# Attention on one core: another engine copies the output, another order of ScalarE's copies and exponentials, and narrower blocks for the row sums

## The chip, the cores and the metric

The kernel runs on one core of a Trainium2 chip. The metric is the device time of one execution in microseconds (us). The time before is the median of three runs.

## The reference

```python
g = _gn(x)                              # x: (8, 32, 32, 768); 32 groups, eps 1e-5
qkv = g @ qkv_w.T + qkv_b               # 12 heads of 64; L = 1024 tokens per image
bias = rel_h_attn[..., :, None] + rel_w_attn[..., None, :]     # q @ rel_pos tables, per head
scores = einsum('bnqd,bnkd->bnqk', q, k) * 64 ** -0.5 + bias   # (8, 12, 1024, 1024)
attn = softmax(scores, axis=-1)
out = einsum('bnqk,bnkd->bnqd', attn, v)
return x + (out @ proj_w.T + proj_b)
```

All is float32.

## The kernel before

Three phases follow each other: `project_qkv` (group norm and the projections, scratch in HBM), `attend` (the attention), `project_out`. The change lies in `attend`.

`attend` works through 48 *pairs* n (8 images times 6 pairs of heads). The two heads of a pair are e = 0 and 1. Every engine has a program of its own, written out by hand in the order in which it shall run, and waits on semaphores; nothing is reordered by a scheduler. Pairs 0 to 2 and 45 to 47 are written out, the others are two pairs per turn of a hardware loop.

A pair has eight *steps* kb, one for each block of 128 keys. TensorE (PE) makes, for each head, the transposed scores of the step in PSUM tile `ps_s` (three products of two 512-column halves: `q_hi`·`k_hi`, `q_lo`·`k_hi`, and `q_max`·`k_lo`, which adds the negated row maximum). ScalarE (ACT) takes the exponential of it into `prob` (`exp(n, kb, e)`, 128x1024). One step later TensorE multiplies `prob` with `v` and accumulates in `ps_o` (`values(n, kb)`: four float32 matmuls with 64-column weights; head 0 writes partitions 0 to 63, head 1 partitions 64 to 127). GpSimd (POOL) adds the `prob` tiles up in `prob_sum`. The scores of the next step can only start in a head's `ps_s` when that head's exponential has read it.

Into the first two steps of pair n, its *head*, falls work for other pairs:

- **Chunks.** The relative-position rows of pair n+2 are made in four chunks c0 to c3 by `offsets` (two matmuls into `aux`), and ScalarE copies each chunk from `aux` to `offs` in two activations (`copy_offs`, 64x512 each). `aux` has two halves of 512 columns, which the chunks use in turn: c2 waits until c0 is copied, c3 until c0 and c1 are.
- **Output of pair n-1.** Its last `values` run in step 0. `ps_o` is copied to `raw` (`copy_output`), and `values(n, 0)` in step 1 waits for that copy (`raw_out`) before it overwrites `ps_o`.
- **Row sums of pair n-1.** `denominators(n-1)` at the end of step 1 sums `prob_sum` over the partitions by a matmul with a matrix of ones, into `aux`; it waits for all four chunk copies (`offs_out`), because it overwrites `aux`. ScalarE copies the sums to `den` (`copy_denominators`), and from there they go through HBM to VectorE's reciprocal and back as `rec`.
- VectorE (DVE) multiplies `raw` by `rec` for pair n-2 (`normalise`), and splits `rel` rows for pair n+1 (`split_rel`). From step 2 on it reduces the row maxima of pair n+1 from tiles that TensorE makes in `aux` between the scores; the first of these tiles waits for the copy of the row sums (`den_out`).

TensorE's order at a head is: step 0 of the scores with chunk c0, the last `values` of pair n-1 and chunks c1 and c2 between them; then step 1: scores of head 0, chunk c3, scores of head 1, `values(n, 0)`, `denominators(n-1)`; then step 2.

Of the kernel before, what the change touches and what calls it, by code (L numbers as in the profile page):

```python
# [31 lines left out]
P = 128  # L32
B, HS, WS, C = 8, 32, 32, 768
T = HS * WS
HALF = T // 2
NH, D = 12, 64
NPAIR = NH // 2
NIT = B * NPAIR
# [335 lines left out]
def attend(nc, qk_hi, qk_lo, v_pairs, rel_tables, one_hots, identity, rel_scratch, den_scratch, rec_scratch, o_pairs,  # L374
# [6 lines left out]
    with ExitStack() as ctx:  # L381
# [16 lines left out]
        prob = sb("prob", [P, 2, SLOTS, T], F32)  # L398
        prob_sum = sb("prob_sum", [P, 2, T], F32)
        raw = sb("raw", [P, T], F32)  # L400
        den = sb("den", [P, T], F32)
        den_cols = sb("den_cols", [P, 2 * T // P], F32)
        rec_cols = sb("rec_cols", [P, 2 * T // P], F32)
        rec = sb("rec", [P, T], F32)
# [78 lines left out]
        def _(sp):  # L483
# [48 lines left out]
            def reshape_denominators(n):  # L532


                sp.wait_ge(den_out, n + 1)
                sp.dma_start(den_scratch, den[0:P:D, :]).then_inc(den_stored, 16)
                sp.wait_ge(den_stored, 16 * (n + 1))
                sp.dma_start(den_cols[:, :], den_scratch.rearrange("e (p j) -> (e p) j", j=2 * T // P)).then_inc(den_in, 16)
                sp.wait_ge(rec_small, n + 1)
                sp.dma_start(rec_scratch.rearrange("e (p j) -> (e p) j", j=2 * T // P), rec_cols[:, :]).then_inc(rec_stored, 16)  # L540
                if positive(n):
                    sp.wait_ge(o_done, n)
                sp.wait_ge(rec_stored, 16 * (n + 1))
                for e in range(2):
                    src = bass.AP(rec_scratch.tensor, e * T, [[0, D], [1, T]])
                    sp.dma_start(rec[own[e], :], src).then_inc(rec_in, 16)
# [91 lines left out]
        @block.scalar  # L638
        def _(act):
            act.wait_ge(tables_in, 16 * 4)  # L640
            nc.scalar.activation(table_hi[:, :], offs[:, 0, 0:P], ACT.Identity).then_inc(table_hi_done, 1)
            act.wait_ge(tables_done, 1)

            def copy_offs(n, chunks=range(4)):
                for c in chunks:
                    e, half = c // 2, c % 2
                    act.wait_ge(offs_done, 4 * n + c + 1)
                    if half == 0 and positive(n):
                        act.wait_ge(offs_stored, 32 * n)
                    cols = slice(half * HALF, (half + 1) * HALF)  # L650
                    nc.scalar.activation(offs[own[0], e, cols], aux[own[0], cols], ACT.Identity).then_inc(offs_out, 1)

                    nc.scalar.activation(offs[own[1], e, :].rearrange("p (w h) -> p h w", h=HS)[:, half * HS // 2:(half + 1) * HS // 2, :],
                                         aux[own[1], cols].rearrange("p (h w) -> p h w", w=WS), ACT.Identity).then_inc(offs_out, 1)

            def rel_high(n, s):

                act.wait_ge(rel_in, 64 * (n + 1))
                for axis in range(2):
                    raw_rows, high, _ = rel_rows(n, s, 1, axis)  # L660
                    nc.scalar.activation(high, raw_rows, ACT.Identity).then_inc(rel_hi_done[1], 1)  # L661

            def copy_q(n, s):
                act.wait_ge(hi_in, 16 * 4 * (n + 1))
                for e in range(2):
                    nc.scalar.activation(q_max[s][own[e], e, :], words(q_hi[s][own[e], e, :]), ACT.Identity).then_inc(q_copied, 1)

            def copy_output(n):
                act.wait_ge(pv_done, KB * (n + 1))
                if positive(n):  # L670
                    act.wait_ge(o_done, n)
                nc.scalar.activation(raw[:, :], ps_o[:, :], ACT.Identity).then_inc(raw_out, 1)

            def copy_denominators(n):
                act.wait_ge(den_done, n + 1)
                if positive(n):
                    act.wait_ge(den_stored, 16 * n)
                nc.scalar.activation(den[:, :], aux[:, :], ACT.Identity).then_inc(den_out, 1)

            copy_offs(0)  # L680
            act.wait_ge(consts_in, 16 * 3)
            for s in range(2):
                for e in range(2):
                    nc.scalar.activation(k_hi[s][own[1 - e], e, :], raw[own[1 - e], :], ACT.Identity).then_inc(one_hots_out, 1)
            copy_offs(1)
            rel_high(0, 0)
            copy_q(0, 0)

            def exp(n, kb, e):
                act.wait_ge(s_done, SCORES * n + 2 * kb + e + 1)  # L690

                if positive(KB * n + kb - SLOTS + 1):
                    act.wait_ge(pv_done, KB * n + kb - SLOTS + 1)
                    summed = max(kb - SLOTS, 1) if kb >= SLOTS else kb - SLOTS + 1
                    act.wait_ge(sums[e], (KB - 1) * n + summed)
                nc.scalar.activation(prob[:, e, kb % SLOTS, :], ps_s[:, e, :], ACT.Exp).then_inc(exp_done, 1)  # L696

            def pair(n, s):
                for kb in range(KB):
                    for e in range(2):  # L700
                        if kb == 0 and before(n, NIT - 2):
                            copy_offs(n + 2, (e,))
                        exp(n, kb, e)
                    if kb == 0 and positive(n):
                        copy_output(n - 1)
                    if kb == 0 and before(n, NIT - 2):
                        copy_offs(n + 2, (2, 3))
                    if kb == 1 and positive(n):
                        copy_denominators(n - 1)
                    if kb == 2 and before(n, NIT - 1):  # L710
                        rel_high(n + 1, 1 - s)
                    if kb == 3 and before(n, NIT - 1):
                        copy_q(n + 1, 1 - s)
                    if kb == 5 and isinstance(n, int):
                        k = wp_part[n]
                        act.wait_ge(wp_in, 16 * (k + 1))
                        nc.scalar.activation(wp_hi[:, k, :], wp_raw[:, :], ACT.Identity).then_inc(wp_hi_done, 1)
            pairs(act, pair)
            copy_output(NIT - 1)

        @block.vector
        def _(dve):
# [35 lines left out]
            def invert_denominators(n):  # L758
# [2 lines left out]
                    dve.wait_ge(rec_stored, 16 * n)  # L761
                nc.vector.reciprocal(rec_cols[:, :], den_cols[:, :]).then_inc(rec_small, 1)

            def normalise(n):

                dve.wait_ge(rec_in, 32 * (n + 1))
                dve.wait_ge(raw_out, n + 1)
                if positive(n):
                    dve.wait_ge(o_stored, 16 * n)
                nc.vector.tensor_tensor(o[:, :], raw[:, :], rec[:, :], ALU.mult).then_inc(o_done, 1)  # L770
# [8 lines left out]
            def pair(n, s):  # L779

                if positive(n - 1):
                    normalise(n - 2)
                if before(n, NIT - 1):
                    split_rel(n + 1, 1 - s)
                for kb in range(1, KB):
                    tiles = range(FIRST_TILE[kb], FIRST_TILE[kb] + PER_STEP[kb]) if before(n, NIT - 1) else ()

                    for t in tiles:
                        row_max(n + 1, t)
                    if kb == 4 and positive(n):  # L790
                        invert_denominators(n - 1)
                    if kb == 6 and isinstance(n, int):
                        k = wp_part[n]
                        dve.wait_ge(wp_hi_done, k + 1)
                        nc.vector.tensor_tensor(wp_lo[:, k, :], wp_raw[:, :], words(wp_hi[:, k, :]),
                                                ALU.subtract).then_inc(wp_lo_done, 1)
                if before(n, NIT - 1):
                    negate_max(n + 1)
            pairs(dve, pair)
            normalise(NIT - 2)  # L800

            dve.wait_ge(den_done, NIT)
            dve.wait_ge(o_done, NIT - 1)
# [7 lines left out]
        def _(pe):  # L811
# [70 lines left out]
            def denominators(n):  # L882

                if before(n, NIT - 3):
                    pe.wait_ge(offs_out, 8 * (n + 4))
                if before(n, NIT - 1):
                    pe.wait_ge(max_t_done, n + 2)
                for e in range(2):
                    pe.wait_ge(sums[e], (KB - 1) * (n + 1))
                for half in range(2):  # L890
                    for e in range(2):
                        cols = slice(half * HALF, (half + 1) * HALF)
                        mm = nc.tensor.matmul(aux[own[e], cols], ones[:, :], prob_sum[:, e, cols], start=True, stop=True)  # L893
                mm.then_inc(den_done, 1)

            pe.wait_ge(tables_done, 1)
# [251 lines left out]
```

## Time and profile before

| | |
|---|---|
| median of 3 runs | 4185.65 us (4184.6 to 4186.35) |
| the profiled execution: time, span | 4185.69 us, 4183.6 us |
| busy share of the span: PE, PE weight loads, VectorE, ScalarE, GpSimd | 96%, 67%, 46%, 42%, 45% |

The attention takes the time from about 1227 to 3770 us. Busy shares are means over the three phases, and a matmul's end is modelled, so a busy TensorE is not one at its peak. In the rows below "idle before" is the time in which an engine did nothing ahead of an instruction, with what ended it. "PEld" are TensorE's weight loads.

### The profile page before, as it was taken

The page shows a single profiled execution, that of the slowest core. Times are in us where ns is not written, and L with a number is a line of the kernel's source. Part 1 is how long each engine was busy: PE and PEld are TensorE (multiplying, and loading weights), DVE is VectorE, ACT ScalarE, POOL GpSimd, SP SyncE. Part 2 cuts the span into 40 slices and gives each one's busy share as a digit, 9 for nine tenths or more (in the row PEclk, how much of TensorE's full clock was granted, in tenths as well). Part 3 has the DMA queues.
Part 4 walks back from the last instruction along what each step waited for, and adds up shares of the span by engine and source line. Part 5 has one row for each costly group of instructions (what it writes and reads, how often), then busy time and mean ns, then how long its engine had stood idle before and what let it go on. Part 6 is the DMA issues. An engine that isn't in the chain of part 4 may idle for free. (4 is left out here: it accounts for less than half of the span.)

```text
span 4183.6 us, 54140 instructions
## 1 busy us (share of the span) xinstructions
PE 4031.9 (96%) x17552; PEld 2782.6 (67%) x17552; DVE 1918.8 (46%) x2504; ACT 1761.9 (42%) x1908; POOL 1878.7 (45%) x782
## 2 busy tenths in 40 slices
PE   6999999999978999999999999999999999998999
PEld 5889898888965555555555555555555555546887
DVE  5222213222116655555555555555555555643332
ACT  3212112121125555555555555555555555541111
POOL 1000000000005777777777777777777777770000
PEclk9999999999988999999999999999999999998999
DMA  5333423423245544444444444454455444425554
GB/s 199 133 117 122 147 102 136 143 100 140 100 129 130 124 122 121 121 121 121 121 121 121 121 121 124 124 126 124 124 124 123 123 123 121 115 59 184 198 191 155
DMA packets 446019, 540.51 MB, mean 129 GB/s; under 512 B 237871, under 2 KB 288047, under 8 KB 444813
## 3 DMA queue, kind: packets, MB, share of 16 engines
q1 hardware_dynamic: 445964, 539.79, 45.1%
q8 instruction: 34, 0.56, 0.1%
q14 instruction: 21, 0.16, 0.0%
HBM read 312.02 MB, written 227.26 MB: 129 GB/s over the span
## 5 line engine op out<-in xcount | busy, mean ns | idle before, releaser
L746 DVE TENSOR_REDUCE half_max<-aux 128x1 f32<-128x512 f32 x1504 | 1011.5, 688 | 924.2 <-PE aux L843 904.3
L634 POOL TENSOR_TENSOR prob_sum<-prob_sum,prob 128x1024 f32<-128x1024 f32 x576 | 1380.6, 2430 | 20.8 <-POOL q_lo L476 18.4
L696 ACT ACTIVATE prob<-ps_s 128x1024 f32<-128x1024 f32 x768 | 782.4, 1026 | 827.8 <-PE ps_s L867 793.9
L878 PE MATMUL ps_o<-prob,v 128*64 128x512 f32 x3072 | 743.6, 605 | 0.0
L843 PE MATMUL aux<-k_hi,q_hi 128*128 128x512 f32 x1504 | 579.1, 410 | 3.9 <-DVE half_max L746 3.9
L609 POOL MEMSET offs<- 128x128 f32 x1 | 0.2, 205 | 1197.7 <-POOLq L66 1197.7
L867 PE MATMUL ps_s<-q_hi,k_hi 128*128 128x512 f32 x1536 | 500.6, 407 | 17.7 <-ACT prob L696 17.7
L631 POOL TENSOR_TENSOR prob_sum<-prob 128x1024 f32<-128x1024 f32 x96 | 227.4, 2389 | 593.7 <-PE aux L893 563.7
L867 PE MATMUL ps_s<-q_max,k_lo 128*128 128x512 f32 x1536 | 481.4, 395 | 0.0
L867 PE MATMUL ps_s<-q_lo,k_hi 128*128 128x512 f32 x1536 | 478.3, 392 | 0.0
L346 PE MATMUL ps_qkv<-x_hi,w_hi 128*128 128x512 f32 x1152 | 450.1, 391 | 9.2 <-issue 9.2
L346 PE MATMUL ps_qkv<-x_lo,w_hi 128*128 128x512 f32 x1152 | 449.3, 390 | 0.0
L346 PE MATMUL ps_qkv<-x_hi,w_lo 128*128 128x512 f32 x1152 | 449.3, 390 | 0.0
L843 PEld LDWEIGHTS aux<-k_hi,q_hi 128*128 128x128 f32 x1504 | 263.6, 187 | 250.8 <-issue 190.7
L878 PEld LDWEIGHTS ps_o<-prob,v 128*64 128x64 f32 x3072 | 186.3, 136 | 354.2 <-issue 351.7
L867 PEld LDWEIGHTS ps_s<-q_hi,k_hi 128*128 128x128 f32 x1536 | 276.4, 190 | 145.7 <-ACT prob L696 94.6
L205 ACT ACTIVATE out_slots<-ps_qkv,bias 128x512 fp32r<-128x512 f32 x192 | 132.1, 688 | 569.4 <-PE ps_qkv L346 569.3
L304 DVE SCALAR_TENSOR_TENSOR out_slots<-ps_qkv,bias,out_slots 128x512 fp32r<-128x512 f32 x192 | 143.0, 748 | 493.2 <-ACT out_slots L205 493.2
L867 PEld LDWEIGHTS ps_s<-q_max,k_lo 128*128 128x128 f32 x1536 | 284.7, 188 | 96.1 <-issue 36.5
L867 PEld LDWEIGHTS ps_s<-q_lo,k_hi 128*128 128x128 f32 x1536 | 288.8, 188 | 67.4
L476 POOL TENSOR_TENSOR q_lo<-rel,q_hi 32x1024 fp32r<-32x1024 f32 x96 | 254.3, 2649 | 49.3 <-ACT q_hi L661 28.6
L356 PE MATMUL ps_qkv<-w_hi,x_hi 128*128 128x384 f32 x768 | 257.4, 335 | 1.0 <-DVE w_lo L241 1.0
(82 smaller groups left out, 4677.2 us busy)
## 6 DMA issues: line engine op xcount, KB each, us to landing
rel_d<-offs SPq DMA_DIRECT2D x96, 512.0 KB, 2.9
q_hi_d<-out_slots SPq DMA_DIRECT2D x96, 256.0 KB, 2.1
q_lo_d<-out_slots SPq DMA_DIRECT2D x96, 256.0 KB, 2.3
k_hi_d<-out_slots SPq DMA_DIRECT2D x96, 256.0 KB, 2.1
k_lo_d<-out_slots SPq DMA_DIRECT2D x96, 256.0 KB, 2.3
v_d<-out_slots SPq DMA_DIRECT2D x128, 192.0 KB, 2.1
qp<-q_hi_d SPq DMA_DIRECT2D x48, 512.0 KB, 6.3
qp<-q_lo_d SPq DMA_DIRECT2D x48, 512.0 KB, 7.9
```

Source lines behind the costliest of these rows:

```text
L205: nc.scalar.activation(out_hi[:, s, :].bitcast(F32R), ps[:, g % BANKS, :], ACT.Identity, bias=bias[:, g:g + 1]).then_inc(hi_out, 1)
L304: nc.vector.scalar_tensor_tensor(out_lo[:, s, :].bitcast(F32R), ps[:, g % BANKS, :], bias[:, g:g + 1], out_hi[:, s, :], ALU.add, ALU.subtr ...
L346: last_mm = nc.tensor.matmul(out, w[:, k, cols], x[:, h, k, :], start=(k == 0 and j == 0), stop=(k == CB - 1 and j == 2))
L356: last_mm = nc.tensor.matmul(out, x[:, h, k, toks], w[:, k, cols], start=(k == 0 and j == 0), stop=(k == CB - 1 and j == 2))
L476: engine.tensor_tensor(low, raw_rows, words(high), ALU.subtract).then_inc(rel_lo_done[e], 1)
L631: nc.gpsimd.tensor_tensor(prob_sum[:, e, :], prob[:, e, 0, :], prob[:, e, 1, :], ALU.add).then_inc(sums[e], 1)
L634: nc.gpsimd.tensor_tensor(prob_sum[:, e, :], prob_sum[:, e, :], prob[:, e, kb % SLOTS, :], ALU.add).then_inc(sums[e], 1)
L696: nc.scalar.activation(prob[:, e, kb % SLOTS, :], ps_s[:, e, :], ACT.Exp).then_inc(exp_done, 1)
L746: nc.vector.reduce_max(half_max[:, t:t + 1], aux[:, (t % 2) * HALF:(t % 2 + 1) * HALF], AX_X).then_inc(max_done, 1)
L843: mm = nc.tensor.matmul(aux[:, half * HALF:(half + 1) * HALF], q_hi[s][:, e, qb * P:(qb + 1) * P], k_hi[s][:, e, half * HALF:(half + 1) * ...
L867: mm = nc.tensor.matmul(ps_s[:, e, cols], k[s][:, e, keys], q[s][:, e, cols], start=(j == 0), stop=(j == 2))
L878: mm = nc.tensor.matmul(ps_o[own[e], cols], v[s][:, kb, own[e]], prob[:, e, kb % SLOTS, cols], start=(kb == 0), stop=(kb == KB - 1))
```

## The change

VectorE makes `copy_output`, behind `normalise` and ahead of `split_rel`. ScalarE makes both exponentials of step 0 with only chunk c0 ahead of them, then c1 and c2, then both exponentials of step 1, then c3. The row sums of all pairs but the last are four matmuls with 32-column weights, one for each head and half, each with a block of 32 partitions of its own in the first 512 columns of `aux`; the copy of them and its way through HBM follow that form.

```diff
-                sp.dma_start(den_scratch, den[0:P:D, :]).then_inc(den_stored, 16)
+                sp.dma_start(den_scratch.rearrange("e (h t) -> (e h) t", h=2), den[0:P:QUAD, :]).then_inc(den_stored, 16)
...
-                nc.scalar.activation(den[:, :], aux[:, :], ACT.Identity).then_inc(den_out, 1)
+                nc.scalar.activation(den[:, :], aux[:, 0:HALF], ACT.Identity).then_inc(den_out, 1)
...
-                        if kb == 0 and before(n, NIT - 2):
-                            copy_offs(n + 2, (e,))
+                        if kb == 0 and e == 0 and before(n, NIT - 2):
+                            copy_offs(n + 2, (0,))
                         exp(n, kb, e)
-                    if kb == 0 and positive(n):
-                        copy_output(n - 1)
                     if kb == 0 and before(n, NIT - 2):
-                        copy_offs(n + 2, (2, 3))
+                        copy_offs(n + 2, (1, 2))
+                    if kb == 1 and before(n, NIT - 2):
+                        copy_offs(n + 2, (3,))
                     if kb == 1 and positive(n):
                         copy_denominators(n - 1)
...
+            def copy_output(n):
+                dve.wait_ge(pv_done, KB * (n + 1))
+                if positive(n):
+                    dve.wait_ge(o_done, n)
+                nc.vector.tensor_copy(raw[:, :], ps_o[:, :]).then_inc(raw_out, 1)
...
                     normalise(n - 2)
+                if positive(n):
+                    copy_output(n - 1)
...
+                    for g in range(4):
+                        cols = slice(g % 2 * HALF, (g % 2 + 1) * HALF)
+                        mm = nc.tensor.matmul(aux[g * QUAD:(g + 1) * QUAD, 0:HALF], ones[:, 0:QUAD], prob_sum[:, g // 2, cols],
+                                              start=True, stop=True)
```

ScalarE's rows at the head of a written-out pair, before; they begin with the exponential of head 0 in step 0, behind the two copies of c0. `prob` rows are exponentials, each pair of `offs` rows copies one chunk.

```order
L696 ACTIVATE prob<-ps_s 128x1024 [waits sum0,pv_done,s_done]
L651 ACTIVATE offs<-aux 64x512 [waits offs_done]
L653 ACTIVATE offs<-aux 64x16x32
L696 ACTIVATE prob<-ps_s 128x1024 [waits sum1,pv_done,s_done]
L672 ACTIVATE raw<-ps_o 128x1024 [waits o_done,pv_done]
L651 ACTIVATE offs<-aux 64x512 [waits offs_stored,offs_done]
L653 ACTIVATE offs<-aux 64x16x32
L651 ACTIVATE offs<-aux 64x512 [waits offs_done]
L653 ACTIVATE offs<-aux 64x16x32
L696 ACTIVATE prob<-ps_s 128x1024 [waits sum0,pv_done,s_done]
L696 ACTIVATE prob<-ps_s 128x1024 [waits sum1,pv_done,s_done]
L678 ACTIVATE den<-aux 128x1024 [waits den_stored,den_done]
```

The same place of the changed kernel:

```order
L691 ACTIVATE prob<-ps_s 128x1024 [waits sum0,pv_done,s_done]
L691 ACTIVATE prob<-ps_s 128x1024 [waits sum1,pv_done,s_done]
L652 ACTIVATE offs<-aux 64x512 [waits offs_done]
L654 ACTIVATE offs<-aux 64x16x32
L652 ACTIVATE offs<-aux 64x512 [waits offs_stored,offs_done]
L654 ACTIVATE offs<-aux 64x16x32
L691 ACTIVATE prob<-ps_s 128x1024 [waits sum0,pv_done,s_done]
L691 ACTIVATE prob<-ps_s 128x1024 [waits sum1,pv_done,s_done]
L652 ACTIVATE offs<-aux 64x512 [waits offs_done]
L654 ACTIVATE offs<-aux 64x16x32
L673 ACTIVATE den<-aux 128x512 [waits den_stored,den_done]
```

The copy of the output is gone; c1 stands behind the second exponential, and c3 behind all four.

TensorE's rows in step 1, in the loop, before, from chunk c3 (`aux<-qp`) over the scores of head 1 to the row sums (`aux<-prob_sum,ones`) and the first scores of step 2:

```order
L825 MATMUL aux<-qp,table_hi 128x512 [waits offs_out,qp_in]
L826 MATMUL aux<-qp,table_lo 128x512
L867 MATMUL ps_s<-q_hi,k_hi 128x512 [waits exp_done]
L867 MATMUL ps_s<-q_hi,k_hi 128x512
L867 MATMUL ps_s<-q_lo,k_hi 128x512 x2
L867 MATMUL ps_s<-q_max,k_lo 128x512 x2
L878 MATMUL ps_o<-prob,v 64x512 [waits exp_done,raw_out]
L878 MATMUL ps_o<-prob,v 64x512 x3
L893 MATMUL aux<-prob_sum,ones 64x512 [waits sum0,sum1,max_t_done,offs_out]
L893 MATMUL aux<-prob_sum,ones 64x512 x3
L867 MATMUL ps_s<-q_hi,k_hi 128x512 [waits exp_done]
```

The end of this stretch in the changed kernel, from `values` on:

```order
L881 MATMUL ps_o<-prob,v 64x512 [waits exp_done,raw_out]
L881 MATMUL ps_o<-prob,v 64x512 x3
L902 MATMUL aux<-prob_sum,ones 32x512 [waits sum0,sum1,max_t_done,offs_out]
L902 MATMUL aux<-prob_sum,ones 32x512 x3
L870 MATMUL ps_s<-q_hi,k_hi 128x512 [waits exp_done]
```

TensorE's order and its waits are the same; only the width of the row sums' blocks is another.

## Rows read from the trace of the kernel before

**Rows 1.** Windows, one pair's rest: busy PE, PEld, DVE, ACT, POOL, granted clock, DMA.

```profile
1817.03:1853.40 36.37, 36.37 (x155) 21.91 (x154) 21.88 (x34) 18.65 (x17) 35.25 (x15) 1.00 0.50 117
```

**Rows 2.** Waits of PE: us in total, times, longest us.

```profile
PE aux L893 <- ACT offs L653: 34.5, 45, 0.8
```

**Rows 3.** Timeline of PE at one head: start, us, instruction, idle before.

```profile
1807.65 0.62 PE L867 MATMUL ps_s<-q_max,k_lo 128*128 128x512 f32 x2
...
1809.81 0.50 PE L825 MATMUL aux<-qp,table_hi 128*128 128x512 f32 x1
1810.15 0.40 PE L826 MATMUL aux<-qp,table_lo 128*128 128x512 f32 x1
1810.86 0.73 PE L867 MATMUL ps_s<-q_hi,k_hi 128*128 128x512 f32 x2 [0.32 <-ACT prob L696]
1811.43 0.62 PE L867 MATMUL ps_s<-q_lo,k_hi 128*128 128x512 f32 x2
1811.89 0.62 PE L867 MATMUL ps_s<-q_max,k_lo 128*128 128x512 f32 x2
1812.44 1.94 PE L878 MATMUL ps_o<-prob,v 128*64 128x512 f32 x8
1815.16 1.94 PE L893 MATMUL aux<-prob_sum,ones 128*64 128x512 f32 x8 [0.78 <-ACT offs L653]
1817.03 0.73 PE L867 MATMUL ps_s<-q_hi,k_hi 128*128 128x512 f32 x2
```

**Rows 4.** Timeline of ACT at the same head.

```profile
1807.09 1.03 ACT L696 ACTIVATE prob<-ps_s 128x1024 f32<-128x1024 f32 x1 [0.93 <-PE ps_s L867]
1808.02 0.58 ACT L651 ACTIVATE offs<-aux 64x512 f32<-64x512 f32 x1
...
1809.78 1.03 ACT L696 ACTIVATE prob<-ps_s 128x1024 f32<-128x1024 f32 x1
1810.70 1.02 ACT L672 ACTIVATE raw<-ps_o 128x1024 f32<-128x1024 f32 x1
1811.61 0.58 ACT L651 ACTIVATE offs<-aux 64x512 f32<-64x512 f32 x1
...
1813.27 0.59 ACT L651 ACTIVATE offs<-aux 64x512 f32<-64x512 f32 x1
...
1814.94 1.94 ACT L696 ACTIVATE prob<-ps_s 128x1024 f32<-128x1024 f32 x2
...
1818.87 1.03 ACT L696 ACTIVATE prob<-ps_s 128x1024 f32<-128x1024 f32 x1 [0.71 <-PE ps_s L867]
```

**Rows 5.** Timeline of PE later in the pair: head 1's last scores of a step.

```profile
1838.52 0.62 PE L867 MATMUL ps_s<-q_max,k_lo 128*128 128x512 f32 x2
```

**Rows 6.** Timeline of ACT: the exponential that reads them.

```profile
1839.19 1.02 ACT L696 ACTIVATE prob<-ps_s 128x1024 f32<-128x1024 f32 x1 [0.71 <-PE ps_s L867]
```

**Rows 7.** Timeline of the weight loads inside the row sums at 1815.16.

```profile
1815.61 0.17 PEld L893 LDWEIGHTS aux<-prob_sum,ones 128*64 128x64 f32 x2 [0.26 <-issue]
1816.04 0.17 PEld L893 LDWEIGHTS aux<-prob_sum,ones 128*64 128x64 f32 x2 [0.26 <-issue]
```

**Rows 8.** Timeline of DVE at the same head.

```profile
1802.29 1.22 DVE L770 TENSOR_TENSOR o<-raw,rec 128x1024 f32<-128x1024 f32 x1
...
1819.40 2.06 DVE L746 TENSOR_REDUCE half_max<-aux 128x1 f32<-128x512 f32 x3 [8.62 <-PE aux L843]
```

**Rows 9.** Tile raw: ns min/median/max, first and last start in us.

```profile
L770 DVE TENSOR_TENSOR o<-raw,rec x47: 1211/3070/3530, 1388.3 to 3745.7; 128x1024 f32<-128x1024 f32 x47
```

**Rows 10.** Tile half_max: VectorE reading 128x1024 from PSUM.

```profile
L775 DVE TENSOR_REDUCE half_max<-ps_s x16: 1211/1221/1225, 1261.5 to 1280.9; 128x2 f32<-128x1024 f32 x16
```

**Rows 11.** Timeline of PE in pair 46, whose head has no chunks.

```profile
3672.31 1.89 PE L893 MATMUL aux<-prob_sum,ones 128*64 128x512 f32 x8
3674.12 0.73 PE L867 MATMUL ps_s<-q_hi,k_hi 128*128 128x512 f32 x2
```

**Rows 12.** Timeline of PE: the last pair's row sums.

```profile
3758.39 3.68 PE L893 MATMUL aux<-prob_sum,ones 128*64 128x512 f32 x8 [3.97 <-POOL prob_sum L634]
```

More of the change, by code:

```diff
@@ L35 @@
 HALF = T // 2
+QUAD = P // 4
 NH, D = 12, 64
@@ L400, in attend @@
         raw = sb("raw", [P, T], F32)
-        den = sb("den", [P, T], F32)
+        den = sb("den", [P, HALF], F32)
         den_cols = sb("den_cols", [P, 2 * T // P], F32)
@@ L666, in copy_q @@
                     nc.scalar.activation(q_max[s][own[e], e, :], words(q_hi[s][own[e], e, :]), ACT.Identity).then_inc(q_copied, 1)
[L668 to L672, printed above, removed]
             def copy_denominators(n):
@@ L718, in _ @@
             pairs(act, pair)
-            copy_output(NIT - 1)
         @block.vector
@@ L800, in _ @@
             normalise(NIT - 2)
+            copy_output(NIT - 1)
             dve.wait_ge(den_done, NIT)
@@ L889, in denominators @@
                     pe.wait_ge(sums[e], (KB - 1) * (n + 1))
[L890 to L893, printed above, removed]
+                if isinstance(n, int) and n == NIT - 1:
+                    for half in range(2):
+                        for e in range(2):
+                            cols = slice(half * HALF, (half + 1) * HALF)
+                            mm = nc.tensor.matmul(aux[own[e], cols], ones[:, :], prob_sum[:, e, cols], start=True, stop=True)
+                else:
+                    for g in range(4):
+                        cols = slice(g % 2 * HALF, (g % 2 + 1) * HALF)
+                        mm = nc.tensor.matmul(aux[g * QUAD:(g + 1) * QUAD, 0:HALF], ones[:, 0:QUAD], prob_sum[:, g // 2, cols],
+                                              start=True, stop=True)
                 mm.then_inc(den_done, 1)
```

## The prediction

> **What bounds the kernel now.** I read the table of times first, then the windows, then the list of what TensorE waited for, then the timelines of TensorE and ScalarE at one pair's head, and last VectorE's. From step 2 of a pair to the next pair's head TensorE is busy for all of 36.37 us at a granted clock of 1.00, the upper of its two levels [rows 1]: nothing that ScalarE or VectorE does there can shorten a pair. Idle time lies in the head. In 45 of the 48 pairs the row sums wait for the last chunk copy, 0.78 us each, 34.5 us in all [rows 2, 3], and head 1's scores of step 1 wait 0.32 us for their exponential [rows 3]. So a pair's length is decided by when the row sums start and how long they take; everything behind them follows at TensorE's pace. I forecast the moment at which step 2 starts, 1817.03 in the pair shown [rows 3].
>
> What sets that moment is ScalarE. From 1807.09 to 1814.92 (exp, c1, exp, output copy, c2, c3) each of its activations starts as the one before it ends [rows 4]; c3's second copy ends just before the exponential at 1814.94, and the sums start at 1815.16.
>
> **The change, step by step, at this head.**
>
> *The second exponential comes first.* Its scores' last group starts at 1807.65 [rows 3]. Where ScalarE was free, an exponential started 0.67 us after such a group (1838.52 to 1839.19) [rows 5, 6]. So it starts at 1808.32, behind the first exponential's end at 1808.12, instead of 1809.78: 1.46 us sooner.
>
> *c1 comes later.* A copy starts 0.93 us after the exponential ahead of it (1807.09 to 1808.02) [rows 4]: c1 at 1809.25 instead of 1808.02. TensorE's chunk c3 began 1.79 us after c1's start (1808.02 to 1809.81) [rows 3, 4], so it begins at 1811.04 instead of 1809.81. Behind c3 on TensorE, in order, are head 1's scores. A group of two matmuls behind a stop takes 0.57 us to the next group (1810.86 to 1811.43), and c3 (1809.81, 1810.15) will be such a group, so unhindered they start at 1811.61 instead of 1810.86. The wait that the earlier exponential removes (0.32) is thus replaced by a longer one for c1, and head 1's scores and `values` come 0.75 us later: `values` at 1813.19, busy to 1815.13.
>
> *ScalarE's chain to c3.* c2 starts 1.76 us after c1 (as 1808.02 to 1809.78), at 1811.01; the first exponential of step 1 is 1.66 us later (as c2 to c3, 1811.61 to 1813.27), at 1812.67; each exponential takes 0.92 to the next start (1809.78 to 1810.70), so the second is at 1813.59 and c3 at 1814.51 [rows 4]. The second exponential's scores do not hold it: their last group moves from 1811.89 to 1812.64, plus 0.67 is 1813.31. The sums started 1.89 us after c3's first copy (1813.27 to 1815.16) [rows 3, 4]: now 1816.40, which is 1.24 us later. The output copy left this chain (0.91 us, 1810.70 to 1811.61), but two exponentials entered it ahead of c3 (1.84), and the start moves from 1809.78 less to the net of these.
>
> *The row sums get shorter.* They take 1.87 us to the next scores (1815.16 to 1817.03) [rows 3]. Their eight records run in four beats of two; the loads inside are 0.43 us apart (1815.61, 1816.04) [rows 7], one beat. With four blocks the eight records make two beats of four if four stream at once as two do now: 0.86 less, 1.01 us. Step 2 then starts at 1817.41 instead of 1817.03: **+0.38 us per pair**, 45 times, +17.1.
>
> *Pairs 46 and 47* have no chunks; there the sums follow `values` without idle time, 3672.31 to 3674.12 [rows 11], and the two beats are a gain: 2 x 0.86 = -1.7. The last pair's own sums keep the old form. Pair 0 has no row sums ahead of it; I leave it at nothing.
>
> *What costs nothing.* The copy on VectorE has no row. It is bounded by ScalarE's 1.02 [rows 4] and VectorE's slowest 128x1024 operation, 3.53 [rows 9]; I take 1.22, its read of 128x1024 from PSUM [rows 10]. It can start when `values` of pair n-1 are done, before the exponential at 1807.09, and `normalise` ahead of it is over by then even at its slowest (1802.29 + 3.53) [rows 8, 9]. `values(n, 0)` needs it at 1813.19: 6.1 us of cover, more than either bound. Behind it `split_rel` starts later by the copy, and VectorE idles 8.62 us before the first row maximum at 1819.40 [rows 8]. If this cover were gone, `values` would wait. The copy of the sums reads half as many columns; behind it the next exponential had waited 0.71 us for TensorE anyway [rows 4]. On SP's queue the two stores of the chunks wait for c1 and c3, 1.2 us longer, and behind them stand the low-half loads for pair n+1, its `v` and the sums' store; those loads are used a pair later and the sums' way ends in the next pair, tens of us on.
>
> The sum: 4185.69 (this execution; the median is 4185.65) + 17.1 - 1.7 = **4201.1 us**, +0.37%.
>
> *The bounds.* c1 took 1.76 us to the next start, c2 1.66 [rows 4]. If c1 takes as little in its new place, each pair is 0.10 us shorter: 0.28 x 45 - 1.7, 4196.6. The four-block sums lie between 1.01 (four at once, the most that four blocks allow) and 1.87 (no overlap beyond two), which is +0.38 to +1.24 per pair; I take the first, since two blocks overlap fully in rows 7. With a quarter of the 0.86 lost (my choice for the forecast's own upper end) a pair is +0.60, and the time 4211.
>
> How far four blocks overlap is where the Trainium skill speaks against the two beats: "TensorE: Matmul & The Clock Gate", Measured speedup vs the span model, gives 2.38 times for three 32-column blocks, 79% of full overlap. As an estimate from that page, the 3.44 us of the eight records alone become 1.09 instead of 0.86, a pair +0.61, and the sum 4212; no row here has three or four blocks, and the forecast's own range takes none of its ends from the page.
>
> **Rivals.**
>
> *The saving shows in full (faster).* If c3's copy were not later, the sums would start at 1815.16 and each of 47 pairs would gain 0.86: 4145 us. For it speaks that the chain loses the 0.91 of the output copy; against it that two exponentials stand ahead of c3 in the new order. It decides at c3's first copy: up to 1814.13 (1813.27 + 0.86) a pair does not get longer; I work out 1814.51.
>
> *No change that can be told.* About 0.2%, 8.4 us, is what a measurement of this kernel can tell from no change. c3 starting between 1813.98 and 1814.35 gives within that. ScalarE's five links would have to be 0.16 to 0.53 us shorter in all; their spacing in rows 4 leaves 0.10.
>
> *The blocks overlap less.* With half of the saving lost a pair is +0.81: 4221. With all of it lost (two at a time, as now) the later start costs 1.24 x 45: 4241. For it speaks that no row shows four blocks, against it the full overlap of two [rows 7].
>
> *TensorE's clock falls.* The head gets two idle stretches on TensorE of about 1.2 us each or a little more (before c3, before the sums). After 3.97 us idle the same sums took 3.68 us instead of 1.94, the lower level [rows 12]. If the sums ran so in 45 pairs, another 1.0 us each: 4246. Against it: the present stops of 0.78 leave the clock at 1.00 next to them [rows 1, 3].
>
> **How the numbers follow.** Forecast 0.64 (its own range is 4197 to 4211), half of the overlap lost 0.09, all of it 0.05, the clock 0.02: slower 0.80. No change 0.12. Faster 0.08. The likeliest is 4201. The range runs from 4180, inside the no-change case, to 4228, above the half-lost one; it leaves out the full saving (0.08) below, and all overlap lost and the clock (0.07) above, and part of the no-change case.
>
> **What would show it.** Right: head 1's scores of step 1 wait for a chunk copy instead of an exponential; ScalarE without idle time from the second exponential to c3's end; the sums' wait for `offs` grows from 0.78 to about 1.3 us, and their own length falls to about 1.0; step 2 starts about 10.3 us after the first exponential instead of 9.9 (1807.09 to 1817.03). Wrong: sums that start before 1815.8 on this pair's clock, sums of 1.9 us, a granted clock below 1.00 in the heads, or `values` waiting for VectorE's copy.

## The result and the profile after

The changed kernel took 4199.67 us, the median of 9 runs (4195.66 to 4201.53), beside 4186.23 of 9 runs of the kernel before: 1.0032 times, with a 95% interval of 1.0022 to 1.0043. The forecast was 4201. The execution profiled below took 4200.51 us, 14.8 more than the one profiled before.

The first line of the page of the changed kernel, and from its list of waits those of TensorE (engine, tile, line, releaser: us in all, times, longest us):

```profile
span 4198.4 us, 54182 instructions
```

```profile
PE aux L902 <- ACT offs L654: 64.3, 45, 1.5
PE aux L828 <- ACT offs L654: 54.9, 51, 1.4
...
PE ps_s L870 <- ACT prob L691: 2.7, 4, 1.1
```

L902 are the row sums, L828 the chunks. The sums' wait for the chunk copies has grown from 34.5 to 64.3 us [rows 2], 1.43 a pair in the same 45 pairs, and chunk c3 has a wait of its own. That of the scores for an exponential is left in four places; before, it stood in fifty:

```profile
PE ps_s L867 <- ACT prob L696: 17.7, 50, 1.1
```

TensorE's timeline at the head of the pair that was shown for before. All of it is 5.33 us later in the execution, mostly since earlier pairs took longer; less that, the times of the two traces can be compared.

```profile
1813.50 0.73 PE L870 MATMUL ps_s<-q_hi,k_hi 128*128 128x512 f32 x2
...
1814.53 0.63 PE L870 MATMUL ps_s<-q_max,k_lo 128*128 128x512 f32 x2
1816.26 0.51 PE L828 MATMUL aux<-qp,table_hi 128*128 128x512 f32 x1 [1.10 <-ACT offs L654]
1816.61 0.40 PE L829 MATMUL aux<-qp,table_lo 128*128 128x512 f32 x1
1816.84 0.62 PE L870 MATMUL ps_s<-q_hi,k_hi 128*128 128x512 f32 x2
...
1818.30 1.94 PE L881 MATMUL ps_o<-prob,v 128*64 128x512 f32 x8
1821.68 1.06 PE L902 MATMUL aux<-prob_sum,ones 128*32 128x512 f32 x8 [1.44 <-ACT offs L654]
1822.68 0.73 PE L870 MATMUL ps_s<-q_hi,k_hi 128*128 128x512 f32 x2
```

The order of work is that of [rows 3], but the idle 0.32 ahead of head 1's scores has become 1.10 ahead of c3 (L828), and the 0.78 ahead of the sums 1.44. The eight records of the sums (L902) take 1.00 to the next scores instead of 1.87.

ScalarE's timeline there:

```profile
1812.42 1.03 ACT L691 ACTIVATE prob<-ps_s 128x1024 f32<-128x1024 f32 x1 [0.96 <-PE ps_s L870]
1813.64 1.03 ACT L691 ACTIVATE prob<-ps_s 128x1024 f32<-128x1024 f32 x1 [0.19 <-PE ps_s L870]
1814.56 0.58 ACT L652 ACTIVATE offs<-aux 64x512 f32<-64x512 f32 x1
1815.16 1.05 ACT L654 ACTIVATE offs<-aux 64x512 f32<-64x512 f32 x1
1816.23 0.59 ACT L652 ACTIVATE offs<-aux 64x512 f32<-64x512 f32 x1
1816.85 1.11 ACT L654 ACTIVATE offs<-aux 64x512 f32<-64x512 f32 x1
1817.99 1.94 ACT L691 ACTIVATE prob<-ps_s 128x1024 f32<-128x1024 f32 x2
1819.81 0.58 ACT L652 ACTIVATE offs<-aux 64x512 f32<-64x512 f32 x1
1820.42 1.02 ACT L654 ACTIVATE offs<-aux 64x512 f32<-64x512 f32 x1
1822.80 0.60 ACT L673 ACTIVATE den<-aux 128x512 f32<-128x512 f32 x1 [1.36 <-PE aux L902]
```

From the second exponential at 1813.64 to the end of c3's copy no row has idle time in brackets: ScalarE is one unbroken chain, and TensorE's sums start 0.24 us after c3's second copy ends (1820.42 + 1.02), the same distance as before. In [rows 4] c3's copy came ahead of the exponentials of step 1, here it stands behind them.

The windows of the stretch from step 2 to the next pair's head (from:to, us, busy us and instructions of PE, PEld, DVE, ACT, POOL, granted clock, DMA share, GB/s):

```profile
1822.68:1859.02 36.34, 36.34 (x156) 21.88 (x153) 21.86 (x34) 18.20 (x17) 35.20 (x15) 1.00 0.52 126
```

TensorE is busy throughout, as in [rows 1]: what a head loses is not made up. Read from the start of the transposes of the row maxima, a mark that opens every head, to step 2, the 42 loop pairs have heads of 15.64 us instead of 15.29 in the mean, and 36.37 instead of 36.35 behind them. The line of these transposes (records, duration min/median/max, first and last start), after and then before:

```profile
L852 PE MATMUL aux<-ident,mx x48: 328/329/472, 1282.7 to 3729.2; 128*128 128x128 f32 x48
```

```profile
L849 PE MATMUL aux<-ident,mx x48: 329/329/473, 1282.4 to 3711.2; 128*128 128x128 f32 x48
```

The 47 pairs between the first and the last mark take 2446.5 us, 17.7 more than 2428.8.

### The profile page after: what moved, and what is told of

Its sections match the earlier page's. It is cut to its first block and busy times, and to the rows that moved or that the text cites. A ratio compares the mean times of both kernels' runs of the same rounds, so it can differ in the third digit from the quotient of the medians.

```text
span 4198.4 us, 54182 instructions
## 1 busy us (share of the span) xinstructions
PE 3980.2 (95%) x17552; PEld 2768.6 (66%) x17552; DVE 1957.0 (47%) x2552; ACT 1695.8 (40%) x1860; POOL 1872.5 (45%) x782
```

## The experiments

The theory: ScalarE's order sets the start of the row sums. An exponential that stands ahead of c3's copy puts that copy later by its 0.92 us, and from the end of `values` on TensorE waits for it. Moving the output copy and narrowing the sums are each a gain by itself, and the order costs more than both bring. The rivals: one of those two parts costs time by itself; TensorE's stop at c3, ahead of head 1's scores, is the cause; the stops make the clock fall. Each kernel ran 4 times beside 7 runs of the kernel before (medians 4185.73 for the first four kernels, 4186.7 for the others).

**e1: the changed kernel with ScalarE's old order.**

```diff
-                        if kb == 0 and e == 0 and before(n, NIT - 2):
-                            copy_offs(n + 2, (0,))
+                        if kb == 0 and before(n, NIT - 2):
+                            copy_offs(n + 2, (e,))
...
-                        copy_offs(n + 2, (1, 2))
-                    if kb == 1 and before(n, NIT - 2):
-                        copy_offs(n + 2, (3,))
+                        copy_offs(n + 2, (2, 3))
```

> The changed kernel with ScalarE's old order (c0, exponential, c1, exponential, c2, c3, two exponentials); VectorE's copy and the 32-column blocks stay. If ScalarE's chain up to c3's copy sets the start of the row sums, the chain is now 0.91 us shorter than before: c3's first copy at 1812.36 on the clock of the pair shown, the sums at 1814.3 to 1814.4 (then the end of values holds them), step 2 at 1815.35 instead of 1817.03: 1.68 us less in 45 pairs, 1.7 in pairs 46 and 47, so 4109 us. If the new order is what helps and the blocks or VectorE's copy are what costs, it is slower than the changed kernel, over 4200.

Measured: 4106.24 us, 0.9811 times (0.9794 to 0.9827). TensorE's timeline at the same pair:

```profile
1795.58 0.50 PE L826 MATMUL aux<-qp,table_hi 128*128 128x512 f32 x1
...
1796.64 0.73 PE L868 MATMUL ps_s<-q_hi,k_hi 128*128 128x512 f32 x2 [0.32 <-ACT prob L691]
...
1798.22 1.94 PE L879 MATMUL ps_o<-prob,v 128*64 128x512 f32 x8
1800.13 1.06 PE L900 MATMUL aux<-prob_sum,ones 128*32 128x512 f32 x8
1801.13 0.73 PE L868 MATMUL ps_s<-q_hi,k_hi 128*128 128x512 f32 x2
```

Neither c3 nor the sums (L900) has idle time: the sums follow `values`, and heads are 13.61 us long. The two other parts cost nothing and bring 80 us; undoing ScalarE's order alone is worth 93.

**e2: that order alone, on the kernel before.** ScalarE still copies the output, behind the second exponential, and the sums have 64 columns.

```diff
-                        if kb == 0 and before(n, NIT - 2):
-                            copy_offs(n + 2, (e,))
+                        if kb == 0 and e == 0 and before(n, NIT - 2):
+                            copy_offs(n + 2, (0,))
...
-                        copy_offs(n + 2, (2, 3))
+                        copy_offs(n + 2, (1, 2))
+                    if kb == 1 and before(n, NIT - 2):
+                        copy_offs(n + 2, (3,))
```

> The kernel before with ScalarE's new order alone; ScalarE still copies the output (behind the second exponential) and the row sums are 64 columns wide. If the chain to c3 sets the sums, both the output copy and the two exponentials stand ahead of c3: c3's first copy at 1815.41, sums at 1817.28, step 2 at 1819.15: 2.12 us more in 45 pairs, 4281 us. If exponentials that come first are a gain by themselves (the 0.32 us that head 1's scores waited), it is 14 us faster than before, 4172.

Measured: 4299.18 us, 1.0273 times (1.0256 to 1.0290), 18 more than expected. TensorE's waits, and its timeline at one head:

```profile
PE aux L827 <- ACT offs L653: 94.9, 51, 2.3
...
PE aux L895 <- ACT offs L653: 37.2, 41, 1.4
```

```profile
1561.56 0.50 PE L827 MATMUL aux<-qp,table_hi 128*128 128x512 f32 x1 [2.00 <-ACT offs L653]
...
1562.15 1.05 PE L869 MATMUL ps_s<-q_hi,k_hi 128*128 128x512 f32 x2
1563.00 1.05 PE L869 MATMUL ps_s<-q_lo,k_hi 128*128 128x512 f32 x2
```

With the output copy in the chain as well, c3 (L827) waits 2.00. Behind that stop groups of two scores start 0.85 apart, where in the changed kernel they are 0.46 apart (1816.84, 1817.30): this is the lower level of the clock. The windows of two heads, one without and one with such a fall (the clock is the third number from the end):

```profile
1497.70:1515.10 17.40, 13.96 (x59) 7.30 (x57) 8.70 (x6) 11.24 (x13) 3.02 (x2) 1.00 0.42 117
1551.40:1569.60 18.20, 15.56 (x60) 8.12 (x58) 8.31 (x6) 11.31 (x13) 3.12 (x2) 0.91 0.40 113
```

At a clock of 1.00 a loop pair's head is 17.38 us, 2.09 more than before, which is the part expected (94 us over 45 pairs). In 27 of the 42 loop pairs it is longer, up to 18.45; these 27 heads have a granted clock of 0.90 or 0.91 in the mean, the other 15 have 1.00, and the excesses come to 17 us together: the rest of the miss. So the order costs what the chain says, and here the clock in addition.

**e3: the narrow row sums alone, on the kernel before.**

```diff
-                nc.scalar.activation(den[:, :], aux[:, :], ACT.Identity).then_inc(den_out, 1)
+                nc.scalar.activation(den[:, :], aux[:, 0:HALF], ACT.Identity).then_inc(den_out, 1)
...
+                    for g in range(4):
+                        cols = slice(g % 2 * HALF, (g % 2 + 1) * HALF)
+                        mm = nc.tensor.matmul(aux[g * QUAD:(g + 1) * QUAD, 0:HALF], ones[:, 0:QUAD], prob_sum[:, g // 2, cols],
+                                              start=True, stop=True)
```

> The kernel before with the 32-column row sums alone. If four blocks stream at once, as the changed kernel's trace shows, and nothing behind the sums takes the place of the saving, step 2 starts 0.87 us sooner in 47 pairs: 4145 us. The exponential that step 2's first scores need ends at 1815.97, just before the 1816.16 at which they would start, so it should not hold them. If the saving in the sums turns into a wait for that exponential, less than half of it: above 4165.

Measured: 4142.94 us, 0.9900 times (0.9883 to 0.9916). The sums wait as before and are shorter, 1.00 to the next scores:

```profile
1807.37 1.07 PE L900 MATMUL aux<-prob_sum,ones 128*32 128x512 f32 x8 [0.78 <-ACT offs L654]
1808.37 0.73 PE L868 MATMUL ps_s<-q_hi,k_hi 128*128 128x512 f32 x2
```

**e4: the output copy on VectorE alone, on the kernel before.**

```diff
-                    if kb == 0 and positive(n):
-                        copy_output(n - 1)
...
+                nc.vector.tensor_copy(raw[:, :], ps_o[:, :]).then_inc(raw_out, 1)
...
+                if positive(n):
+                    copy_output(n - 1)
```

> The kernel before with VectorE's copy of the output alone. If the chain to c3 sets the sums, they start when values end, 0.8 us sooner, in 45 pairs: 4150 us; in pairs 46 and 47 nothing. If the copy is off the path (ScalarE had time for it) there is no change, 4186; if VectorE's copy comes later than ScalarE's did and values wait for it, it is slower.

Measured: 4148.91 us, 0.9912 times (0.9895 to 0.9929). The 0.78 of idle time is gone from ahead of the sums, which keep their 1.87:

```profile
1806.66 1.94 PE L893 MATMUL aux<-prob_sum,ones 128*64 128x512 f32 x8
1808.53 0.73 PE L867 MATMUL ps_s<-q_hi,k_hi 128*128 128x512 f32 x2
```

The rival of a part that costs by itself is out: e3 brings 43 us, e4 37, and e1, which has both, 80.

**e5: the changed kernel with c3 copied ahead of both exponentials of step 1**, and **e7: between the two.** First the diff of e5, then that of e7.

```diff
-                        copy_offs(n + 2, (1, 2))
-                    if kb == 1 and before(n, NIT - 2):
-                        copy_offs(n + 2, (3,))
+                        copy_offs(n + 2, (1, 2, 3))
```

```diff
                         exp(n, kb, e)
+                        if kb == 1 and e == 0 and before(n, NIT - 2):
+                            copy_offs(n + 2, (3,))
...
-                    if kb == 1 and before(n, NIT - 2):
-                        copy_offs(n + 2, (3,))
```

> The changed kernel with c3's copy ahead of both exponentials of step 1 (c0, two exponentials, c1, c2, c3, two exponentials). If ScalarE's chain up to c3 sets the row sums, it is two exponentials (1.84 us) shorter, the end of values (1814.84 on the clock of the pair shown) holds the sums instead, and step 2 starts at 1815.84 instead of 1817.03: 1.19 us less than before in 45 pairs and 1.3 in pairs 46 and 47, 4131 us. If it is the exponentials first in step 0 that cost, it stays near the changed kernel, 4200.

> The changed kernel with c3's copy between the two exponentials of step 1. One exponential (0.92 us) instead of two leaves the chain: sums at 1815.45, step 2 at 1816.45, 0.58 us less than before in 45 pairs, 4159 us. The rival by which the order of the exponentials is not the cause gives the changed kernel's 4200.

Measured: e5 4132.19 us, 0.9870 times (0.9854 to 0.9887); e7 4159.88 us, 0.9938 times (0.9921 to 0.9954). TensorE's timeline in e5, and its waits in e7:

```profile
1800.09 0.51 PE L826 MATMUL aux<-qp,table_hi 128*128 128x512 f32 x1 [1.10 <-ACT offs L654]
...
1804.01 1.06 PE L900 MATMUL aux<-prob_sum,ones 128*32 128x512 f32 x8
1805.00 0.73 PE L868 MATMUL ps_s<-q_hi,k_hi 128*128 128x512 f32 x2
```

```profile
PE aux L828 <- ACT offs L654: 55.0, 51, 1.4
PE aux L902 <- ACT offs L654: 24.5, 45, 0.6
```

With two, one and no exponential of step 1 ahead of c3's copy the sums wait 1.44, 0.54 (24.5 over 45) and 0 us, and the time is 4200, 4160, 4132. One place in the order moved, and nothing else: the wait follows it by 0.9 us until `values` become the later of the two. Chunk c3's own stop of 1.10 is the same in all three (55.0 us in e7's list, 54.9 in the changed kernel's), so it isn't what tells them apart.

The new order has a second cost besides c3's place. e5 and e1 differ only in whether c1's copy stands behind or ahead of the second exponential, and e1 is 26 us faster. In both the sums follow `values`, but in e5 c3's stop of 1.10 makes head 1's scores and `values` later, and its heads take 14.13 us where e1's take 13.61. Of the 93 us that the new order costs, 67 go with c3's place and 26 with c1's. So TensorE's stop at c3 is a cost too, once nothing behind it waits longer.

**e6: TensorE's chunk c3 behind head 1's scores**, so that the stop at c3 no longer holds them.

```diff
-                    if kb == 1 and i == 3 and before(n, NIT - 2):
+                    if kb == 1 and i == 5 and before(n, NIT - 2):
                         offsets(n + 2, (3,))
```

> The changed kernel with chunk c3 behind head 1's scores on TensorE, so that these scores no longer stand behind the wait for c1's copy (1.10 us). If ScalarE's chain sets the sums, they start when they did, since ScalarE is busy without a break up to c3's copy: step 2 at 17.35 as in the changed kernel, 4200 us, and the wait ahead of the sums grows by about what the wait ahead of head 1's scores loses. If the wait for c1 in front of head 1's scores is what costs, it is 0.7 us less in 45 pairs than the changed kernel: near 4167.

Measured: 4234.01 us, 1.0115 times (1.0098 to 1.0132), 34 more than expected and 67 more than the rival. TensorE's timeline at one pair, and then at the next:

```profile
1563.81 1.11 PE L902 MATMUL aux<-prob_sum,ones 128*32 128x512 f32 x8 [2.75 <-ACT offs L654]
1564.85 1.22 PE L870 MATMUL ps_s<-q_hi,k_hi 128*128 128x512 f32 x2
1565.87 1.06 PE L870 MATMUL ps_s<-q_lo,k_hi 128*128 128x512 f32 x2
...
1617.42 1.07 PE L902 MATMUL aux<-prob_sum,ones 128*32 128x512 f32 x8 [2.78 <-ACT offs L654]
1618.42 0.73 PE L870 MATMUL ps_s<-q_hi,k_hi 128*128 128x512 f32 x2
1618.99 0.62 PE L870 MATMUL ps_s<-q_lo,k_hi 128*128 128x512 f32 x2
```

```profile
1564.85:1602.73 37.88, 37.88 (x156) 23.03 (x153) 21.89 (x34) 18.18 (x17) 35.97 (x16) 0.96 0.49 121
1618.42:1654.74 36.32, 36.32 (x156) 21.87 (x152) 21.84 (x34) 18.21 (x17) 35.18 (x15) 1.00 0.53 126
```

The two stops have become one of 2.75, and heads are about as long as in the changed kernel (15.64 to 15.71 in 39 of the 42 loop pairs, up to 15.88 in the others, beside 15.64): there the stop at c3 isn't what sets the sums, ScalarE's chain is. The miss lies behind the heads. In 19 of the 42 loop pairs, and in pair 1, the clock is lower there (the first window, 0.96) and step 2 to the next head takes about 1.6 us longer, 37.88 beside 36.32; these 20 make 31 of the 34 us.

**e8: the changed kernel with the 64-column row sums.**

```diff
-                nc.scalar.activation(den[:, :], aux[:, 0:HALF], ACT.Identity).then_inc(den_out, 1)
+                nc.scalar.activation(den[:, :], aux[:, :], ACT.Identity).then_inc(den_out, 1)
...
+                for half in range(2):
+                    for e in range(2):
+                        cols = slice(half * HALF, (half + 1) * HALF)
+                        mm = nc.tensor.matmul(aux[own[e], cols], ones[:, :], prob_sum[:, e, cols], start=True, stop=True)
```

> The changed kernel with the row sums in 64-column blocks as before (VectorE's copy and ScalarE's new order stay). The sums start at 1816.35 as in the changed kernel and take 1.87 us instead of 1.00: step 2 at 1818.22, 1.19 us later than before in 45 pairs, nothing in pairs 46 and 47: 4240 us. If the sums' wait hid their length, it would stay at 4200.

Measured: 4241.75 us, 1.0130 times (1.0113 to 1.0147). The sums wait the same 1.45 and take 1.87:

```profile
1831.09 1.94 PE L895 MATMUL aux<-prob_sum,ones 128*64 128x512 f32 x8 [1.45 <-ACT offs L653]
1832.96 0.72 PE L869 MATMUL ps_s<-q_hi,k_hi 128*128 128x512 f32 x2
```

The narrow sums save 42 us here and 43 in e3: the saving doesn't depend on what the sums wait for.

## Why the prediction was right, step by step

*The chain.* On the clock of [rows 3, 4] the second exponential started at 1808.31 (forecast 1808.32), c1 at 1809.23 (1809.25), TensorE's c3 at 1810.93 (1811.04), head 1's scores at 1811.51 (1811.61), `values` at 1812.97 (1813.19), c2 at 1810.90 (1811.01), the first exponential of step 1 at 1812.66 (1812.67), c3's copy at 1814.48 (1814.51), and the sums at 1816.35 (1816.40). That these follow from ScalarE's order, and not from another part that came with it, is shown by e1, e5 and e7.

*The sums.* Two beats, 1.00 against 1.01, so the rival of blocks that overlap less is out. The Trainium skill's "TensorE: Matmul & The Clock Gate", Measured speedup vs the span model, would by its 2.38 times for three column blocks have put 1.24 here, as an estimate; the trace has four 32-column blocks at full overlap, and the measurement decides.

*Step 2* started at 1817.35 instead of 1817.41: +0.32 in this pair, +0.35 over the loop pairs' heads, and 0.02 more behind them, where the forecast had +0.38. c1 took 1.67 to the next start and not 1.76, the bound that the prediction had named; but c2 took 1.76 and not 1.66, so the two together came out as forecast, and the first exponential of step 1 is off by 0.01. What is left, 0.06, is a few hundredths at each of the later links. The sign "about 1.3" for the sums' wait came out as 1.44, since `values` ended 0.22 sooner than forecast; that changes nothing, because the wait ends with c3's copy.

*The rest of the sum* was right in size, less so in its parts. Pair 46's sums, 3691.05 to 3692.04, are 0.82 shorter than in [rows 11], forecast 0.86. Between the marks the 42 loop pairs bring 15.4 of the 17.7. Pairs 1, 2 and 45, which are written out, have heads that are 0.51 longer, not 0.38. Pair 0, left at nothing, is 0.8 longer, and behind the heads of pairs 1 and 2 there is 0.5 less and 1.2 more, most of it in TensorE's waits for VectorE's row maxima; no run shows why these differ. The last pair's own sums, which the forecast left as they were, gained 3.4 us:

```profile
3768.00 3.65 PE L881 MATMUL ps_o<-prob,v 128*64 128x512 f32 x16
3773.99 1.94 PE L898 MATMUL aux<-prob_sum,ones 128*64 128x512 f32 x8 [2.34 <-POOL prob_sum L635]
```

The stop ahead of them is 2.34 instead of 3.97, and they take 1.94 instead of 3.68 [rows 12]. GpSimd's last twelve additions, for which they wait, took 28.15 us instead of 29.77: before, two of them lasted 3.10 and 3.38 while VectorE worked beside them, now all last about 2.4, and VectorE's `wp_lo` beside them 14.48 instead of 2.80. The stop is 2.3 in all six kernels with the narrow sums and 4.0 in all four with the wide ones, so it goes with that edit; through which wait isn't shown. The 17.7 between the marks, less 0.7 that the last pair saves up to its last `values` and less the 3.4 at its end, are 13.6 of the 14.8 us by which the profiled executions differ; the other 1.2 lie ahead of the first mark and behind the last sums. The forecast had 15.4. The main term came out by the mechanism that was worked out; but the terms left out, 2.7 up (pair 0, the two rests, the 1.2 outside) and 3.4 down, nearly cancel, and that is luck.

*What was to cost nothing.* VectorE's copy took 1.22 in all 48 pairs:

```profile
L762 DVE COPY raw<-ps_o x48: 1224/1224/1225, 1340.5 to 3775.9; 128x1024 f32<-128x1024 f32 x48
```

No `values` in the pair shown wait for it, and VectorE still idles 7.08 us before the first row maximum (8.62 in [rows 8]). e4 shows the move as a gain by itself, against the rival that it would only shift a wait. The rival of the clock didn't come about in this kernel: the granted clock is 1.00 in the head shown and behind it, and all loop pairs' heads are between 15.62 and 15.66 us. The rival of the full saving fell with c3's copy, which the forecast had put 0.38 us beyond the point that decides.

## What to carry to other kernels

Three edits, two of them worth 1% each, gave a slower kernel, because the third put work ahead of the copies that the bounding engine waits for, above all the one that it waits for last; parts of a change are priced one by one, each by where it leaves the last link of that wait. In an in-order queue, exponentials that nobody waits for soon belong behind a copy that frees a buffer, not ahead of it. Here the old order with the other two edits (e1, 4106 us) is the fastest of all ten kernels, 80 us under the kernel before.

## What the runs showed that I had not expected

About the same idle time on TensorE was followed by different clocks as it was split. In the changed kernel stops of 1.10 and 1.44 us in each head leave it at 2.4 GHz; joined to 2.75 in e6 they are followed by the 1.2 GHz level in 19 of 42 loop pairs, and not in the others, with the same stop (2.78 in the rows shown). In e2 27 of 42 heads with the same stop of 2.00 were longer, at a mean granted clock of 0.90 or 0.91, and the others ran at 1.00; yet 2.34 ahead of the last pair's sums in the changed kernel left them at full speed. So the length of one stop doesn't decide alone; what does stays open.
